# GpSimd adds a bias row earlier in its step of a two-layer quantised FFN kernel

### What does this kernel compute?

```python
# layer 0; cond multiplies each batch element by its own 64 x 64 matrix
h = gelu(silu(bitlinear158(rms_norm(cond0(x)), w1) + b1))      # 512 -> 2048
h = (h - mean(h)) * rsqrt(var(h) + EPS) * ln_g + ln_b
x = x + bitlinear158(rms_norm(h), w2) + b2                     # 2048 -> 512
# layer 1
gate, up = bitlinear(cond1(x), w_gate), bitlinear(cond1(x), w_up)
x = x + bitlinear(fwht(silu(gate) * up), w_down)
```

### What was edited?

One call in GpSimd's step moves up: behind `mean_h` of the same tile instead of behind `rstd_h`. Between the two places lie three column steps of y (`chain_out` 0, 1, 2) and the two of `rstd_h`. No other engine's code changes.

```diff
                 if has(u, i - 5):
                     mean_h(u, i - 5)
+                    residual_bias(u, i - 5)
                 if has(u, i - 8):
                     chain_out(u, i - 8, 0)
                     chain_out(u, i - 8, 1)
...
                 if has(u, i - 5):
                     rstd_h(u, i - 5, 0)
                     rstd_h(u, i - 5, 1)
-                    residual_bias(u, i - 5)
                 if has(u, i - 8):
                     chain_out(u, i - 8, 3)
```

### What did one profiled run look like?

One profiled execution on the slowest core, in us unless ns is written; L12 is line 12 of the kernel. 1 busy time (PEld: TensorE's weight loads), 2 busy tenths in 40 slices (PEclk: granted clock), 3 DMA queues, 4 the chain that ended last, 5 costly groups with the idle time before them and its releaser, 6 DMA issues.

```text
span 1073.9 us, 19675 instructions
## 1 busy us (share of the span) xinstructions
PE 939.6 (87%) x5886; PEld 559.2 (52%) x5886; DVE 942.6 (88%) x960; ACT 934.9 (87%) x1076; POOL 476.7 (44%) x814
## 2 busy tenths in 40 slices
PE   1553599999999999999999999999999999998973
PEld 1441355555555555555555555555555555555541
DVE  2885679999999999999999999999999999998654
ACT  6986889999999999999999999999999999998541
POOL 0023436454454555555545454545555555544110
PEclk9976799999999999999999999999999999999986
DMA  9672000111010001000000011100110100000000
GB/s 360 242 282 108 2 23 24 33 33 34 33 32 32 32 32 32 31 31 12 30 29 25 32 32 32 32 32 32 32 32 32 32 32 22 22 12 20 11 10 10
DMA packets 32490, 52.27 MB, mean 49 GB/s; under 512 B 12228, under 2 KB 12484, under 8 KB 31044
## 3 DMA queue, kind: packets, MB, share of 16 engines
q1 hardware_dynamic: 32452, 51.79, 13.9%
HBM read 43.39 MB, written 8.39 MB: 48 GB/s over the span
## 4 chain that ended last, share of the span: by engine, by line
ACT 33%; issue 24%; PE 18%; POOL 8%; DVE 7%; ACTq 1%; POOLq 0%; DVEq 0%
PE pB L1455 6%; ACT arena L706 5%; ACT scratch L717 5%; ACT arena L757 4%; PE pB L1443 4%; DVE arena L1039 4%; ACT L710 4%; ACT arena L792 4%; PE pB L1378 3%; POOL col L515 2%; ACT hq_t L735 2%; PE pB L1407 2%; PE pB L1390 2%; ACT xq_t L701 2%; ACT arena L710 1%
## 5 line engine op out<-in xcount | busy, mean ns | idle before, releaser
L1390 PE MATMUL pB<-gate_up_t,xq_t 128*128 128x512 bf16 x1024 | 233.0, 381 | 2.3 <-DVE xq_t L1067 1.9
L1390 PEld LDWEIGHTS pB<-gate_up_t,xq_t 128*128 128x128 bf16 x1024 | 100.0, 98 | 125.1 <-DVE xq_t L1067 3.3
L1378 PE MATMUL pB<-ident,arena 128*128 128x128 f16 (+1 forms) x1520 | 144.2, 238 | 23.6 <-ACT arena L792 23.6
L1378 PEld LDWEIGHTS pB<-ident,arena 128*128 128x128 f16 (+1 forms) x1520 | 122.2, 113 | 52.3 <-ACT arena L792 31.1
L1455 PE MATMUL pB<-w_t,hq_t 128*128 128x512 bf16 x512 | 132.4, 382 | 14.3 <-ACT hq_t L735 14.2
L1443 PEld LDWEIGHTS pB<-had,arena 128*128 128x128 f32 x1024 | 130.8, 194 | 24.9 <-issue 15.9
L1390 PE MATMUL pB<-w_t,xq_t 128*128 128x512 bf16 x512 | 132.0, 381 | 3.4 <-DVE down_t L1019 2.3
L1443 PE MATMUL pB<-had,arena 128*128 128x128 f32 x1024 | 131.1, 277 | 0.3 <-ACT low_half L787 0.3
L1455 PE MATMUL pB<-down_t,arena 128*128 128x512 bf16 x512 | 129.9, 388 | 0.0
L507 POOL TENSOR_SCALAR col<-col 128x1 f32<-128x1 f32 x32 | 32.6, 1020 | 206.0 <-ACT arena L710 197.3
L1039 DVE SCALAR_TENSOR_TENSOR arena<-arena,col,lnb_rows 128x2048 f32<-128x2048 f32 x31 | 103.7, 3346 | 19.6 <-POOL col L519 19.5
(11 more groups left out here) (128 smaller groups left out, 1840.9 us busy)
## 6 DMA issues: line engine op xcount, KB each, us to landing
x<-in_x_dram SPq DMA_DIRECT2D x32, 256.0 KB, 2.8
xb<-in_x_dram SPq DMA_DIRECT2D x32, 256.0 KB, 2.8
out_dram<-arena SPq DMA_DIRECT2D x32, 256.0 KB, 2.0
gate_up_t<-in_L_ffn_w_dram SPq DMA_DIRECT2D x4, 1024.0 KB, 9.0
arena<-in_L_ffn_w_dram SPq DMA_DIRECT2D x4, 1024.0 KB, 13.9
arena<-in_L_ffn_w_gate_dram SPq DMA_DIRECT2D x4, 1024.0 KB, 19.7
arena<-in_L_ffn_w_up_dram SPq DMA_DIRECT2D x4, 1024.0 KB, 5.7
arena<-in_L_ffn_w_down_dram SPq DMA_DIRECT2D x4, 1024.0 KB, 6.8
```

The lines of the kernel that those rows point to most:

```text
L1378: last = nc.tensor.transpose(dst[:, b * P:(b + 1) * P], src[:, (first + b) * P:(first + b + 1) * P], eye[:, :])
L1390: last = nc.tensor.matmul(dst[:, :], x_t[:, k, :], w_t[:, k, n * D:(n + 1) * D], start=(k == 0), stop=(k == KD - 1))
```

### How long did it take before?

| what | before |
|---|---|
| median of 3 runs | 1074.61 us (1074.56 to 1075.24) |
| the profiled execution: its time, its span | 1075.66 us, 1073.9 us |
| TensorE busy, share of the span | 939.6 us, 87% |
| VectorE busy | 942.6 us, 88% |
| ScalarE busy | 934.9 us, 87% |
| GpSimd busy | 476.7 us, 44% |
| ScalarE idle before round_h (L728), released by GpSimd L544 | 37.3 us |
| VectorE idle before norm (L1039), released by GpSimd L519 | 19.5 us |
| ScalarE idle before round_y (L792), released by GpSimd L600 | 14.8 us |

### What happened to the run time?

The edit saved 1.0% of the run time.

The kernel after takes 1063.87 us (median of 4 runs, 1062.43 to 1065.39); the kernel before takes 1074.92 us (median of 4, 1074.56 to 1076.51). The ratio is 0.9895 with a 95% interval of 0.9877 to 0.9912, so the change saves 11.05 us.

A forecast was written before the change was run, and what follows sets the result against it. ScalarE was taken to set the pace, with no engine idle much. Recovering 4 to 6 us of 7.4 and about 1 at the start, together 5.5, gave 1074.6 - 5.5 = 1069.1 us, range 1061.0 to 1074.5.

The forecast's parts named there:

- The norm is held back by the add, by 1.0 us: VectorE's norm (L1039): overlapped by GpSimd's add (L467), it takes 3346 ns against 2343 ns for the like-shaped centring step L1029.
- GpSimd's short L607 would take over the add's place and cost perhaps 0.2 us: At the add's old place beside the norm: L607 costs perhaps 0.2 us, so the norm gains about 0.8 us per tile.
- The new place is free: GpSimd before L592: a 2.47 us wait holds the 1.27 us add, and VectorE's reduction meanwhile should not collide.
- Most of the 0.8 us is not on the path: ScalarE up to the square of v (L723): its own work covers most of the norm's 0.8 us gain.
- Some 4 to 6 us of the 7.4, and about 1 us at the start, together 5.5 us: ScalarE's waits for the norm: 4 to 6 us recovered of 7.4 in 16 waits, about 1 of the first tile's 5.8.
- The wait of ScalarE for GpSimd's chain behind the square stays: ScalarE before it rounds h: its wait for GpSimd's chain remains; no size given.
- The way to the other side: Add delays the reduction or y steps 1.3 us, y's rounding 0.2 us per step; about 1080 us; chance of slower 0.10.

### Why was the prediction right, and where it was too small?

**The main cause.** In the kernel before, GpSimd's add of 128x512 started 0.07 us ahead of VectorE's norm (L1039, two tensor inputs of 128x2048 in SBUF) and held it up: 3.35 us instead of 2.35 us in nearly every tile. ScalarE's square of v reads what the norm writes and started late by it: 0.23 to 0.34 us in 21 of 32 tiles, and 0.8 to 1.0 us in the first three and the last two, where ScalarE had less other work to do meanwhile. Moving the add away ended that, and with it the kernel fell from 1074.92 to 1063.87 us. That the collision is the cause is shown from both sides: with the add left at its old place but cut to 8 of its 512 columns the kernel took 1063.37 us, and with the add early and a second one like it put at the old place it took 1074.74 us.

**"The norm is held back by the add, by 1.0 us": right.** The norm's mean fell from 3346 to 2355 ns. It is a matter of who starts first. With the add put one column step later, so that the norm started 0.17 us ahead of it, the norm took 2.35 us and the add's record grew from 1.27 to 3.32 us. The Trainium skill says this in "SBUF — State Buffer", section "Who interferes with whom": a VectorE instruction with two SBUF inputs contends with a GpSimd instruction that reads SBUF, and "Issue order, not op shape, decides who blocks." These traces agree with it.

**"GpSimd's short L607 would take over the add's place and cost perhaps 0.2 us": wrong, it costs nothing.** In the kernel after this step of 128x1 starts at 634.33, 0.04 us before the norm, and the norm takes 2.35 us. So the norm gained 0.99 us and not 0.8 us. In most steps this matters little, since a delay of 0.2 us would have hidden behind ScalarE's other work in any case.

**"The new place is free": right.** The reduction beside the add takes 2.29 us with it and without it, and GpSimd still waits 1.24 us before the next column step. The same section of the Trainium skill says of `tensor_reduce` that on trn2 it never contends, which the 2.29 us bear out.

**"Most of the 0.8 us is not on the path": right.** VectorE is busy 29.6 us less (942.6 to 913.0), the kernel is 11.05 us shorter. Some 23 us turned into idle time of VectorE before its second residual (L1117). The run with half of the add at each place shows how much is free: the norm came 0.46 us late, and the stretch from the third to the last rounding of h took 820.8 us, against 820.9 us with no delay. It holds less at the two ends of the kernel: in the first three and the last two tiles the square had been 0.8 to 1.0 us late.

**"Some 4 to 6 us of the 7.4, and about 1 us at the start, together 5.5 us": only half of the gain was seen.** The 7.4 us were ScalarE's listed waits for the norm, 16 of them, beside one of 5.8 us at the first tile. The kernel after was ahead by 10.28 us when the last rounding of h began, and by 11.05 us in the medians. By the delay of the square, tile by tile, before less after is 11.07 us, and it splits so:

- The first tile was sized rightly: ScalarE's wait there fell from 5.8 to 4.8 us, by the 1.0 us that was forecast.
- The listed waits were sized a little low: the 7.4 us in 16 waits fell to 1.4 us in one, by 6.0 us, where the sum took 4.5 us. Nor were they mostly in the loop: 3.3 us lay in the second and third tile, 1.6 us in the last two, and only 2.5 us in twelve tiles between.
- The other 4.1 us were a term that the sum put at nothing, because no list of waits shows it. The prediction took ScalarE's loss from the time between the end of one record and the start of the next: 643.61 to 643.73, 0.1 us. Records of ScalarE overlap by 0.11 us when nothing is waited for, so that step lost 0.23 us. This hides about 1.5 us in the listed waits together, and 2.6 us in the 15 tiles that were in no list at all. The six tiles of the middle that gained under 0.2 us are those in which the square of the kernel before was hardly late.

Followed by the starts of the rounding of h, the lead grew by 0.80, 1.16 and 0.57 us in the first three tiles, by 6.4 us over the next 27 and by 1.35 us in the last two, together 10.28 us; the 0.8 us between this and 11.07 us were lost again behind the square.

The two profiled executions differ by another 3.0 us behind that point: the end took 83.5 us before and 80.5 us after. Whether the change has a part in this is open. No norm is left there, and in the 10 us ahead of the last rounding the granted clock was 0.83 in the kernel before (980 to 990 us) and 1.00 in the kernel after (970 to 980 us). With only 8 columns of the add left, the same end took 80.6 us, with a second full add at the old place 83.1 us, and with half of the add there 82.5 us, as if it went with the collision; but with the add one column step later, where those norms were fast, it took 83.6 us.

**"The wait of ScalarE for GpSimd's chain behind the square stays": right,** 37.3 us before and 36.7 us after.

**The way to the other side** (the add delays the steps of y by 1.3 us, 1080 us) did not happen: ScalarE's idle time before the rounding of y is 14.8 us before and after.

### What carries over to other kernels?

When an instruction of VectorE with two tensor inputs in SBUF takes longer in one place than in another with the same shape, look for a wide GpSimd instruction that starts just ahead of it, and place that one beside a reduction, which cost nothing here, or just behind the start of the VectorE instruction, whichever of the two is off the path. Size the gain at the engine that waits, by the distances between the starts of its instructions in steps with and without the delay; the gap between records hides about 0.1 us a step on ScalarE, and with the tiles that no list showed this came to 4 of the 11 us. And count the first and the last tiles by themselves: a delay that mostly hides in the loop counted nearly in full there, and an order that separates two instructions in the loop may not do so before the pipeline has filled.

### What did the runs show of the hardware that was not expected?

- A column step of 128x1 (L607, 0.27 us) or an add of 128x8 (0.20 us) that starts 0.04 to 0.07 us before the norm doesn't lengthen it (2.35 us), while 256 columns (0.73 us) make it 2.81 us and 512 columns (1.27 us) 3.35 us. The two wide ones reach 0.67 and 1.20 us into the norm's record and lengthen it by 0.46 and 1.00 us, so by about 0.2 us less; the short ones reach into it by 0.23 us and 0.13 us, which fits that.
- Both ways of the collision count as busy time of the engine that is held: GpSimd's busy time fell from 476.7 to 412.4 us although it does the same work, mostly because L607 went from a median of 2302 to 264 ns.
- The 128x1 steps L515 and L519 race with the centring step L1029. In the kernel before L515 took 2.31 to 2.37 us in 25 tiles and 0.19 us in 7. In the step where it took 0.19 us (608.96), L519 took 2.46 us, and the norm started 3.17 us after the accumulator read of the variance, instead of 3.42 us in the step where L515 was held. Between the first three and the last two tiles this 0.25 us went with whether ScalarE's square was late: by 0.01 to 0.16 us in the six tiles with the short L515, by 0.23 to 0.34 us in the 21 others.
